# Cross-attention with its loop over four periods replaced by 34 periods written out

**Trace summary.** One profiled execution on the slowest core, in us unless ns is written; L12 is line 12 of the kernel. 1 busy time (PEld: TensorE's weight loads), 2 busy tenths in 40 slices (PEclk: granted clock), 3 DMA queues, 4 the chain that ended last, 5 costly groups with the idle time before them and its releaser, 6 DMA issues. The chain is left out here.

```text
span 1684.8 us, 33766 instructions
## 1 busy us (share of the span) xinstructions
PE 1476.5 (88%) x12152; PEld 948.5 (56%) x12152; DVE 1134.3 (67%) x1787; ACT 787.1 (47%) x1017; POOL 90.3 (5%) x63
## 2 busy tenths in 40 slices
PE   5698936999898998988989889979497999999999
PEld 4587822444343443444434344445375899999998
DVE  7466647888586785877858778726376655555554
ACT  2233311777476574766747667732272322222221
POOL 3122241000000000000000000002000000000000
PEclk9899965899698797998979889998699899999999
DMA  4999999767375665656756565003541111110100
GB/s 123 312 337 338 341 246 122 117 96 108 55 97 78 81 99 78 87 76 94 100 76 88 75 88 74 2 8 108 147 108 54 51 51 51 51 51 30 44 25 25
DMA packets 116885, 176.64 MB, mean 105 GB/s; under 512 B 13103, under 2 KB 77500, under 8 KB 113660
## 3 DMA queue, kind: packets, MB, share of 16 engines
q1 hardware_dynamic: 116732, 174.62, 49.8%
HBM read 111.48 MB, written 62.00 MB: 103 GB/s over the span
## 5 line engine op out<-in xcount | busy, mean ns | idle before, releaser
L696 DVE TENSOR_REDUCE mx<-psum 128x2 f32<-128x1024 f32 x512 | 615.2, 1221 | 143.3 <-PE psum L556 125.5
L651 ACT ACTIVATE probs<-psum 128x1024 f32<-128x1024 f32 x512 | 524.2, 1025 | 267.2 <-PE psum L579 261.6
L596 PE MATMUL psum<-probs,v_st 128*17 128x256 f32 x4096 | 355.8, 415 | 24.7 <-DVE spare L771 20.3
L556 PE MATMUL psum<-k_st,q_st 50*128 50x512 f32 x1024 | 246.5, 479 | 74.5 <-ACT pick L642 30.1
L579 PEld LDWEIGHTS psum<-q_st,k_st 50*128 50x128 f32 x2048 | 165.3, 200 | 257.7 <-issue 156.7
L579 PE MATMUL psum<-q_st,k_st 50*128 50x256 f32 x2048 | 276.2, 350 | 11.5 <-DVE mx L696 7.3
L1339 ACT ACTIVATE hid<-psum,b_cur 128x512 f32<-128x512 f32 x128 | 88.3, 690 | 251.7 <-PE psum L1307 234.8
L1319 PEld LDWEIGHTS psum<-w_parts,hid_parts 128*128 128x128 f32 x1536 | 185.4, 192 | 0.6
L1319 PE MATMUL psum<-w_parts,hid_parts 128*128 128x256 f32 x1536 | 185.6, 283 | 0.0
L1307 PE MATMUL psum<-x_parts,w_parts 128*128 128x512 f32 x768 | 180.6, 396 | 0.0
L556 PEld LDWEIGHTS psum<-k_st,q_st 50*128 50x128 f32 x1024 | 107.7, 207 | 108.2 <-issue 40.8
(11 more groups left out here) (164 smaller groups left out, 1467.9 us busy)
## 6 DMA issues: line engine op xcount, KB each, us to landing
k_st<-k_parts SPq DMA_DIRECT2D x192, 256.0 KB
k_parts<-kparts SPq DMA_DIRECT2D x64, 512.0 KB, 5.1
v_heads<-vals SPq DMA_DIRECT2D x16, 1088.0 KB, 8.6
v_st<-v_heads SPq DMA_DIRECT2D x32, 544.0 KB, 13.5
w<-in_e_w SPq DMA_DIRECT2D x16, 1024.0 KB, 5.1
ctx_a<-in_ctxT SPq DMA_DIRECT2D x32, 256.0 KB, 4.7
qk_stacked<-qk_bf SPq DMA_DIRECT2D x24, 256.0 KB
ctx_b<-in_ctxT SPq DMA_DIRECT2D x32, 128.0 KB, 4.6
```

The source lines that it names most:

```text
L556: mm = pe.matmul(psum[:, m_banks(jj) + h, :], q_st[b][rows, qc * P:qc * P + P], k_st[b][rows, kb * 512:kb * 512 + 512], start=True, stop=True)
L596: mm = pe.matmul(psum[at:at + VW, PV_BANK + of[1] % 2, 0:T], v_st[b][:, h, c * VW:c * VW + VW], probs[:, u % RING, h, k * T:k * T + T], st ...
L651: act.activation(probs[:, u % RING], psum[:, s_banks(jj):s_banks(jj) + 2, :], ACT.Exp).then_inc(s["exp"], 1)
L696: v.tensor_reduce(mx[:, r % 2, jj, :], psum[:, m_banks(jj):m_banks(jj) + 2, :], AX.X, ALU.max).then_inc(s["m_read"], 1)
```

**Timings so far.**

- median of 3 runs: 1688.29 us (1681.44 to 1699.98)
- profiled execution: 1686.61 us, span 1684.8 us
- mean granted clock of TensorE in it: 0.905
- TensorE, matmul: 1476.5 us busy, 88%
- VectorE: 1134.3 us busy, 67%
- ScalarE: 787.1 us busy, 47%
- cross-attention, first to last row maximum (L696): 257.6 to 1083.7 us

**Computes.**

```python
x = x + _L0_xattn_ref(_layernorm(x, axis=-1), ctx_768, ...)

def _L0_xattn_ref(query, key_value, Wq, bq, Wk, bk, Wv, bv, Wo, bo):
    ...
    attn = jnp.einsum('bhqd,bhkd->bhqk', q, k) * scale
    attn = jnp.clip(attn, -CLAMP, CLAMP)
    attn = jax.nn.softmax(attn, axis=-1)
    attn = jnp.where(jnp.any(jnp.isnan(attn)), jnp.asarray(1.0 / Nkv, attn.dtype), attn)
    x = jnp.einsum('bhqk,bhkd->bqhd', attn, v).reshape(B, Nq, Cq)
    return x @ Wo + bo
```

**Patch.** The function that lays out the periods for TensorE, ScalarE and VectorE now calls each of the 34 periods in turn with a plain number. There is no loop and no loop counter on these three engines, so semaphore targets and addresses are constants. The work of a period, its order, the buffers, VectorE's jump in each period and the loop of loads on SyncE stay as they are.

```diff
         def periods(engine, period):
-            for r in range(3):
+            for r in range(PAIRS_ALL + 2):
                 period(0, r)
-            with engine.Fori(0, 7) as i:
-                for r in range(3, 3 + BUFS):
-                    period(i, r)
-            for r in range(3, 6):
-                period(7, r)
```

**Predicted.** It took nearly full TensorE and VectorE to bound a period, with both engines' stands at the jumps on the path. Nearly all of 89 us back, less a few: 1688 - 86 = 1602 us, between 1588 and 1640 us.

**Effect.** The edit saved 5.3% of the run time.

With all 34 periods written out the kernel takes 1603.24 us (1597.87 to 1612.01) against 1694.13 us for the kernel before on the same chip: 0.947 of its time, with a 95% interval of 0.938 to 0.956. The profiled execution has a span of 1597.8 us, 87.0 us less.

What follows compares the result with a forecast made beforehand.

Steps and rivals of the forecast that it cites:

- the jumps back: Head of the loop on three engines: six jumps for seven passes cost 88.7 us, nearly all expected back.
- The few us that were held back for closer transfers and dips of the clock: A few us kept off the 89 us saving, for transfers that follow more closely and occasional clock dips; 86 us forecast.
- The price of a jump: Periods 3 to 31: 734.69 us against 646 us at 23.07 us a period, so 14.8 us for each of six jumps.
- Nothing is removed within a period: Undisturbed period of about 23 us: TensorE and VectorE nearly full, so the change saves nothing inside it.
- The fear that longer code, with VectorE's jump over its unused half, may not arrive in time: Written-out periods: a stall in every second of 28 would cost 207 us, giving 1806 us; slower by over 1% given 0.05.
- the two stands come one after the other and both cost time: At the loop's head TensorE stands 4.04 us, VectorE 4.17 us 14 us later; each feeds the other, both on the path.
- code in sequence runs without stands: The loop's first pass runs code new to these engines, as all written-out code will, and shows no such stall.

**Why the prediction was right.**

**The forecast time, 1602 us, was met (1603.2 us), and for the reason given: the jumps back.** The main cause of the gain is that TensorE and VectorE no longer stand for their instructions at the head of the loop. In the trace before, a packet of instructions arrives within each of these stands. Before, each of six jumps cost TensorE 4.0 us and, 14 us later, VectorE 3.9 us (24.1 and 23.6 us in all), and the granted clock of the stretch was 0.90; after, no such stand is left, the clock is 1.00, and 28 periods take 644 us where they took 735 us. With two jumps left instead of six the kernel took 1637 us, and the periods 30 us more than written out: 15 us a jump, the same price as with six.

That the forecast came within 2 us is in part luck. It took 86 us off a kernel at 1688 us; against the result that kernel measured 1694 us, and 91 us came off. The few us that were held back for closer transfers and dips of the clock were not lost in the periods, which gave 90.7 us back.

**The price of a jump, 14.8 us by the forecast, was measured at 15.1 us.** It is what the 28 periods took above 28 of the loop's first pass, a sixth for each jump. The first pass runs code for the first time, as all written-out code does. That pass was a fair sample: 23.07 us a period in it, 23.00 us in the kernel after.

**"Nothing is removed within a period" held.** The loop computes targets and addresses in each unit, some 2,100 instructions in all that the new kernel does not execute, and yet an undisturbed period took 22.6 us in the loop and 22.7 us written out. With all three engines in a loop of twice the length, where 24 of 28 periods still compute, the cost followed the two jumps that were left.

**The fear that longer code, with VectorE's jump over its unused half, may not arrive in time did not come true.** The pages of the profile show 153 packets of instructions before and 121 after. Code that is run once is fetched once; a body too long to be kept is fetched in each pass. With VectorE alone in the loop, with a body of 515 instructions, the kernel took 1653 us and VectorE stood about 4 us at each jump; with the unused half and the jump over it left out, 192 instructions and the same six jumps back, it took 1604.5 us, VectorE did not stand at the jumps, and no packet for it arrived there. ScalarE's body of 214 instructions jumped in 45 ns. On TensorE the body here, 2,138 instructions from one jump to the next in the trace, stood 4.3 us at a jump, and the body of the loop over the experts, 1,202, stood 0.2 us in the same execution.

This is what the Trainium skill says in "Runtime: NRT & Kernel Launch", section "Instruction fetch mechanics": an engine streams its instructions ahead in sequence, in blocks of 16 KiB, and a taken branch to a page that is not at hand must fetch it first. The traces agree on the stand, and on the blocks for TensorE's queue (1.54 MB in 94 packets is 16.4 KB a packet); the packets of the other queue, VectorE's and ScalarE's, are half as large (0.48 MB in 59 is 8.1 KB), and there the measurement decides. That page's sizes, 512 instructions for most engines and 2,048 for TensorE, agree with these runs: the bodies of 515 and 2,138 instructions are over them and stood, and those of 192, 214 and 1,202 are under them and did not. No body between was run.

**That the two stands come one after the other and both cost time held, but removing one alone does not give its share back.** Six jumps of VectorE alone cost 8.3 us each, and a jump of TensorE alone cost 8.3 us too, against 15.1 us for both: they nearly add up. What the prediction did not foresee is another stand. With VectorE and ScalarE written out and TensorE alone in the loop the kernel took 1706 us, 0.9% more than with all three loops, where half of the gain was to be expected. TensorE then stood a second time in each pass, 3.5 to 3.8 us at one place in the middle of straight code, 28 us behind the jump, which cost 7.3 us more in the second pass. A packet of instructions arrives in each of these stands, so they, too, are for instructions. In the kernel before, VectorE's stand came ahead of that place, and in the passes behind a jump the second stand did not show; with VectorE back in the loop (ScalarE written out) the kernel took 1683 us and had the second stand only in the first pass, where VectorE had not jumped yet. Writing out VectorE alone (TensorE and ScalarE looped) gained nothing, 1718 us; writing out TensorE and ScalarE gave 0.974, all of it 0.947. For the sum this made no difference, as all three loops went at once. Why the packet for that place is asked for so late stays open. That VectorE's stand gives it time fits the later passes, but it is not shown, and it does not explain the first pass of the kernel before: there, too, VectorE had not jumped, yet the packet began at 345.3 us, before TensorE stopped, and the stand was 0.81 us.

**And the first pass was not wholly free of stands.** That one of 0.81 us is too small to touch the average. The forecast that code in sequence runs without stands was a little too smooth: two kernels with TensorE written out and VectorE looped show single ones of TensorE of up to 2.6 and 3.0 us.

**What to carry to other kernels.**

Where an engine of a full pipeline idles at the head of a loop with no cause but issue, look whether a packet of instructions arrives in that time, and price the jump from the trace: the periods over the jump against those of the first pass, which already runs at the speed of written-out code. Shortening a body until it is kept can be worth as much as writing it out: VectorE's loop, cut from 515 to 192 instructions by leaving out a version of the work that these inputs do not take, ran at the full gain with all its jumps (TensorE and ScalarE written out). Do not count on half the gain from treating one engine alone, since the stand of one can hide that of another: here VectorE's loop removed by itself (TensorE and ScalarE still looped) gave 1718 us against 1694 us, while with VectorE's loop alone left in place the kernel took 1653 us.

**What the runs showed of the hardware that was not expected.**

- Fewer instructions are moved by the written-out program than by the loop, 1.65 MB against 2.02 MB (sums of the two instruction queues).
- A jump back has no fixed price: a stand of about 4 us for bodies of 515 instructions on VectorE and 2,138 on TensorE; 0.2 us for 1,202 on TensorE; a branch of under 0.1 us with no stand behind it for 192 on VectorE, and a branch of under 0.1 us for 214 on ScalarE.
- TensorE can stand for its instructions in straight code too: 3.5 to 3.8 us at one place of a pass with VectorE and ScalarE written out, with a packet of instructions arriving in the stand, and 0.8 us at the same place in the first pass of the kernel before.
- After a stand of 4 us the clock is low for a part of the next period. In the window from 745 to 781 us of the kernel before it is 0.76, against 1.00 from 723 to 745 us: full speed and low clock are mixed in it, around two stands of 4.0 and 4.2 us. For the same work from period 3 to 31, TensorE was busy for 50 us longer at a mean clock of 0.90 than at 1.00, more than the 40 us that it stood idle longer.
